# Attention stage: scores one head pair ahead in two slots, keys, queries and outputs turned by DMA

## The chip, the cores and the metric

The kernel runs on all 8 cores of one Trainium2 chip, the same program on each, with one sequence of a batch of 8 per core. The metric is device time of the slowest core in microseconds (us), as the median of runs. Each core has five engines with queues of their own, which wait for each other by semaphores: TensorE (matmul; PE in the rows), VectorE (DVE), ScalarE (ACT), GpSimd (POOL), and SyncE (SP), which here only issues DMAs.

## What is computed

A sandwich of two layers: an RWKV attention with two layer norms, then a two-layer transformer (`DEPTH = 2`) with local attention, between norms. Only the local attention of the transformer's layers is touched. Cut to that:

```python
def local_attention(q, k, v):                   # 8 heads of 64, window of 512
    ...
    sim = jnp.einsum('bhwid,bhwjd->bhwij', bq, bk)
    mask = (i < j) | (i > j + WINDOW) | (j == -1)
    sim = jnp.where(mask, -jnp.finfo(sim.dtype).max, sim)
    attn = jax.nn.softmax(sim, axis=-1)
    out = jnp.einsum('bhwij,bhwjd->bhwid', attn, bv)

def _layer(x, wqkv, qs, ksc, wo, lg, lb, w1, b1, w2, b2):
    h = shift_token(x)
    q, k, v = jnp.split(h @ wqkv, 3, axis=-1)
    ...
    q = l2norm(q) * qs
    k = l2norm(k) * ksc
    q, k = rotary_xpos(q, k)
    o = local_attention(q, k, v)
    x = x + o @ wo
    ...  # feed-forward part: norm, w1, gelu gate, w2, residual
```

## The kernel before

The program has an RWKV front end, then for each of two layers an attention stage and a feed-forward stage. A core's 2,048 rows are 16 tiles of 128 (`NT`). The attention stage is a loop of 16 iterations over these tiles, each over four pairs of heads (`hp`). Every engine has a program written out by hand in its own order; the order of the calls in `attn_pe`, `attn_v`, `attn_s`, `attn_g` and `attn_y` is the order on the engine, and `wait_ge` on another engine's counter is the only link. In iteration n:

- `qkv_pe` (L499) projects tile n+2 to queries, keys and values, 8 matmuls each. ScalarE squares queries and keys (`sq_s`) and copies the values to VR (`vr_s2`), VectorE multiplies by the rotation tables (`rope_v`, three operations each, T tiles) and sums the squares (`ss_v`), ScalarE makes 1/norm as Exp(-0.5 Ln) (`rn_s`), GpSimd adds the two rotated parts (`qkb_g`) and scales (`qkn_g`, to QKB).
- `qkt_pe` (L506) turns QKB of tile n+1 by eight transposes on TensorE, and ScalarE copies the result to QZ (queries, each head padded with zeros to 128 rows) and KR (a ring of eight key tiles) in three operations.
- `score_pe` (L544, masks L549) makes the scores of one pair, up to 5 key blocks of 128 for each of its two heads, 1,280 columns in three PSUM banks. Pairs 0, 1 and 2 use banks 0 to 2, pair 3 uses banks 3 to 5, which it shares with the projections. `max_v` (L1026) takes the negated maximum, `ex_s` (L1413) the exponential and, by a second instruction, its sum (SM).
- `ptr_pe` (L566) turns the probabilities of one head by up to five transposes into bank 6, one head at a time; ScalarE copies head 0 (`pt_s`, L1425) and VectorE head 1 (`pt_v`, L1038) to PTB. `pv_pe` (L584) multiplies them with VR, `on_v` divides by the sums into OTK, `ot_pe` turns that by four transposes, `of_s` copies it to OF, `wo_pe` (L621) multiplies with WOF, and `ya_v` (L1062) adds the result to the rows in YR.
- SyncE (`attn_y`) stores YR, waits for the store, refills YR, and turns the next input by a DMA transpose (`hq_y`, HQ from YT, eight 128x128 blocks). At the end of the stage it loads YL, the first rows of the feed-forward part; VectorE takes their statistics (`zs_v`, L1107) in iterations 14 and 15. GpSimd issues the loads of YT and of the feed-forward weights (`w1_g`).

## Time and profile before

| | us |
|---|---|
| median of 3 timed runs (2104.01 to 2105.4) | 2105.38 |
| profiled execution, slowest core | 2085.4 |
| its span, first to last instruction | 2083.9 |
| spans of the eight cores | 2076.2 to 2083.9 |
| busy: TensorE, VectorE, ScalarE, GpSimd | 1712.3, 1086.1, 926.7, 405.1 |

The profile's page splits the span by engine and by line. Its chain of work that ended last runs through TensorE for 64% of the span, VectorE for 14% and ScalarE for 10%. Busy time of TensorE is by modelled ends of pipelined matmuls, so it doesn't say that the engine works at its peak. The mean granted clock is 0.92 to 0.93 of 2.4 GHz on every core. DMA engines are 16 for each core. The two attention stages are the stretches from 474 to 809 us and from about 1284 to 1617 us; the feed-forward stages, in which TensorE is busy all the time, lie behind them.

### The profile page before, as it was taken

How to read it: one execution, taken by the hardware profiler on the slowest of the kernel's cores; microseconds unless marked ns; L12 is line 12 of the kernel's file. 1: busy time of each engine (PE TensorE's matmuls, PEld its weight loads, DVE VectorE, ACT ScalarE, POOL GpSimd, SP SyncE). 2: the span in 40 equal slices, each digit the busy share in tenths (PEclk: the TensorE clock that was granted, in tenths of full speed). 3: DMA queues.
4: the chain of work that ended last, by engine and by line, in shares of the span. 5: the costliest groups of instructions: out<-in, count | busy, mean ns of one | idle time of the engine just before them, and what ended most of it. 6: DMA issues, size and time to landing. Idle time of an engine off the chain costs nothing.

```text
span 2083.9 us, 32050 instructions; the slowest of 8 cores (2076.2 to 2083.9 us)
## 1 busy us (share of the span) xinstructions
PE 1712.3 (82%) x10168; PEld 848.9 (41%) x10168; DVE 1086.1 (52%) x1576; ACT 926.7 (44%) x1743; POOL 405.1 (19%) x428
## 2 busy tenths in 40 slices
...
GB/s 189 88 21 36 77 45 76 100 204 89 142 116 124 102 137 94 89 122 1 105 18 82 31 130 121 104 114 113 107 109 115 182 57 87 31 112 10 110 13 61
DMA packets 115576, 190.75 MB, mean 92 GB/s; under 512 B 39890, under 2 KB 60882, under 8 KB 115412
## 3 DMA queue, kind: packets, MB, share of 16 engines
q1 hardware_dynamic: 77332, 129.35, 20.0%
q0 software_dynamic: 38080, 59.35, 18.4%
...
## 4 chain that ended last, share of the span: by engine, by line
PE 64%; DVE 14%; ACT 10%; issue 8%; DMA 2%; POOL 1%; DVEq 1%; ACTq 0%; POOLq 0%; SPq 0%
PE bg_l L727 15%; PE by_l L756 15%; PE ba_l L727 14%; PE psa_l L499 6%; PE psa_l L621 3%; PE psa_l L544 3%; DVE MX_l L1026 2%; ACT PRB_l L1413 2%; PE po L430 2%; DVE SS_l L1012 2%; PE pr L415 2%; ACT PTB_l L1425 1%; PE pk L415 1%; DMA YT_l<-ya 1%; PE psa_l L566 1%
## 5 line engine op out<-in xcount | busy, mean ns | idle before, releaser
L1160 DVE SCALAR_TENSOR_TENSOR HACT_l<-ba_l,SMW,GE_l 128x512 bf16<-128x512 f32 x168 | 126.2, 751 | 422.5 <-PE ba_l L727 401.4
L727 PE MATMUL bg_l<-HB_l,W1G_l 128*128 128x512 bf16 x1408 | 334.2, 380 | 0.0
L1514 ACT ACTIVATE GE_l<-bg_l,SMW 128x512 bf16<-128x512 f32 (+1 forms) x176 | 120.9, 687 | 450.0 <-PE bg_l L727 416.5
L727 PE MATMUL ba_l<-HB_l,W1G_l 128*128 128x512 bf16 x1344 | 317.5, 379 | 0.0
L756 PE MATMUL by_l<-W2P_l,HACT_l 128*128 128x512 bf16 x1408 | 307.3, 379 | 0.0
L499 PE MATMUL psa_l<-WQKV_l,HQ_l 128*128 128x512 bf16 x768 | 208.3, 423 | 5.2 <-DVE WR L800 3.7
L727 PEld LDWEIGHTS bg_l<-HB_l,W1G_l 128*128 128x128 bf16 x1408 | 138.3, 98 | 167.9 <-issue 4.0
L1026 DVE TENSOR_REDUCE MX_l<-psa_l 128x2 f32<-128x1280 f32 (+4 forms) x128 | 169.2, 1322 | 70.7 <-PE psa_l L549 40.3
L756 PEld LDWEIGHTS by_l<-W2P_l,HACT_l 128*128 128x128 bf16 x1408 | 137.3, 98 | 163.3
L1413 ACT ACTIVATE PRB_l<-psa_l,MX_l 128x640 bf16<-128x640 f32 (+4 forms) x256 | 183.9, 727 | 40.4 <-DVE MX_l L1026 35.9
L1773 POOL TENSOR_TENSOR YS_l<-YS_l,B2B_l 128x1024 f32<-128x1024 f32 x32 | 75.1, 2348 | 623.3 <-DMA YS_l<-yb 623.3
L727 PEld LDWEIGHTS ba_l<-HB_l,W1G_l 128*128 128x128 bf16 x1344 | 131.5, 98 | 158.6
L566 PE MATMUL psa_l<-CBF,PRB_l 128*128 128x128 bf16 x1120 | 108.4, 225 | 93.0 <-ACT PTB_l L1425 76.2
L430 PE MATMUL po<-WO,WKVR 128*128 128x512 bf16 x192 | 66.9, 525 | 106.2 <-DVE Z L800 78.2
L544 PE MATMUL psa_l<-KR_l,QZ_l 128*128 128x512 bf16 (+3 forms) x504 | 107.7, 299 | 53.0 <-ACT PRB_l L1413 28.7
L1177 DVE TENSOR_TENSOR YS_l<-YS_l,by_l 128x512 f32<-128x512 f32 x64 | 44.0, 687 | 175.8 <-PE by_l L756 174.2
L566 PEld LDWEIGHTS psa_l<-CBF,PRB_l 128*128 128x128 bf16 x1120 | 76.6, 100 | 141.2 <-issue 121.4
L499 PEld LDWEIGHTS psa_l<-WQKV_l,HQ_l 128*128 128x128 bf16 x768 | 76.9, 106 | 94.9 <-issue 37.3
L1715 POOL TENSOR_TENSOR T_l<-T_l 128x512 f32<-128x512 f32 x64 | 80.9, 1266 | 148.0 <-DVE T_l L1003 145.5
L1725 POOL TENSOR_TENSOR QKB_l<-T_l,RN_l 128x1024 bf16<-128x1024 f32 x32 | 60.7, 1898 | 244.6 <-ACT RN_l L1381 233.4
L1364 ACT ACTIVATE SQ_l<-psa_l 128x512 f32<-128x512 f32 x64 | 37.8, 596 | 141.8 <-PE psa_l L499 96.0
L1425 ACT ACTIVATE PTB_l<-psa_l 128x640 bf16<-128x640 bf16 (+4 forms) x128 | 81.4, 636 | 42.6 <-PE psa_l L566 38.5
(153 smaller groups left out, 2362.4 us busy)
## 6 DMA issues: line engine op xcount, KB each, us to landing
...
YL_l<-yb SPq DMA_DIRECT2D x64, 256.0 KB, 4.5
...
```

What stands on the lines that cost most here:

```text
L430: i = pe.matmul(po(g)[:, 512 * half:512 * half + 512], WKVR[:, bb % 2, kc, tc * 128:tc * 128 + 128], WO[:, kc, 512 * half:512 * half + 512 ...
L499: i = pe.matmul(R.qkv(n, w), R.HQ[:, n % 2, kc, :], R.WQKV[:, kc, 512 * w:512 * w + 512], start=(kc == 0), stop=(kc == CH - 1))
L544: i = pe.matmul(S[:, c0:c1], R.QZ[:, h, hp, n % 3, :], R.KR[:, hp, ch[i0][0]:ch[i0][0] + i1 - i0, :], start=True, stop=not masked)
L566: i = pe.transpose(R.ptr()[:, kk * 128:kk * 128 + 128], R.PRB[:, u % 2, h, kk * 128:kk * 128 + 128], cbf("ident"))
L727: i = pe.matmul(bank[:], R.W1G[j // 4][:, kc, s_ % 8 * 128: s_ % 8 * 128 + 128], R.HB[:, kc, :], start=(kc == 0), stop=(kc == CH - 1))
L756: i = pe.matmul(R.BY[half][:], R.HACT[:, j, tc * 128:tc * 128 + 128], R.W2P[:, j, half * 512:half * 512 + 512], start=(j == 0), stop=(j == ...
L1026: v.reduce_max(R.MX[:, u % 2, :], R.score(hp).rearrange("p (h k) -> p h k", h=2)[:, :, 0:nk], axis=AX.X, negate=True).then_inc(dve_done.se ...
L1160: v.scalar_tensor_tensor(R.HACT[pr, j, :], (R.BG if last else R.BA)[jp][pr, :], smw(f"b1i{l}")[pr, 2 * j:2 * j + 1], R.GE[pr, jp, :], ALU. ...
L1413: s.activation(R.PRB[:, u % 2, h, 0:nk], S[:, 640 * h:640 * h + nk], AF.Exp, bias=R.MX[:, u % 2, h:h + 1], accum_out=R.SM[:, n % 2, 2 * hp ...
L1425: s.activation(R.PTB[:, u % 2, 0, 0:nk], R.ptr()[:, 0:nk], AF.Copy).then_inc(act_done.sem, act_done.tick("pt", l, n, hp, 0))
L1514: s.activation(R.GE[po, jp, :], R.BG[jp][pi, :], AF.Gelu, bias=smw(f"b1i{l}")[pi, bc:bc + 1]).then_inc(act_done.sem, act_done.tick("gelu", ...
L1715: g.tensor_tensor(R.T1[:, p, ws], R.T1[:, p, ws], R.T2[:, p, ws], ALU.add).then_inc(pool_done.sem, pool_done.tick("ka", l, n, w))
```

## The change

- Scores: two slots of three banks (pairs 0 and 2, pairs 1 and 3). The score of the next pair is issued in the current pair, in two parts: part 0 holds head 0 and the first three blocks of head 1, part 1 the rest. The turned probabilities go to the first two banks of the pair's own slot, and PV goes to the third. Projections and WO use banks 6 and 7, and are cut into 4, 2 and 2 matmuls as filler (`fill_pe`).
- Sums: VR has a 65th column of ones for each head, so PV gives the sum. A new copy on ScalarE (`oc_s`) takes both heads' output and sum to OS; VectorE makes the reciprocal (`rc_v`); GpSimd scales to OTK (`on_g`).
- Queries, keys and outputs are scaled by GpSimd (queries in two operations, into a zero-padded QB; keys into KB) and turned by DMA transposes on SyncE (`qk_y`: 8 and 4 blocks; `of_y`: 4 blocks). The twelve transposes on TensorE in each iteration and ScalarE's four copies are gone, except for the last tile's output.
- VectorE's, ScalarE's, GpSimd's and SyncE's orders are written anew. The second half of a tile's addition to the residual is one iteration later.

```diff
-                self.SM = asb("SM", [128, 2, 8], F32)
+                self.OS = asb("OS", [128, 2, HEADS, DH + 1], F32)
...
-                self.QKB = asb("QKB", [128, 2, 1024], BF16)
+                self.QB = asb("QB", [128, 2, 1024], BF16)
+                self.KB = asb("KB", [128, 2, 512], BF16)
...
             def score(self, hp):
-                return self.PS[:, self.slot(hp):self.slot(hp) + 1280]
+                o = 1536 * (hp % 2)
+                return self.PS[:, o:o + 1280]
+
+            def turned(self, hp, h):
+                o = 1536 * (hp % 2) + 512 * h
+                return self.PS[:, o:o + 320].bitcast(BF16)
+
+            def opair(self, hp):
+                o = 1536 * (hp % 2) + 1280
+                return self.PS[:, o:o + 2 * DH + 2].rearrange("p (h d) -> p h d", h=2)
...
+                if n < 2:
+                    return self.bank(3 * n + i)
+                return self.bank(7 - (5 * (n - 2) + i) % 2)
+
+            def wo(self, n, half):
+                return self.bank(7 - (5 * (n + 1) + 3 + half) % 2)
...
+                elif n > 1:
+                    pe.wait_ge(act_done.sem, act_done.at("sq", l, n, 0))
+                    pe.wait_ge(dve_done.sem, dve_done.at("t2", l, n, 0))
...
+            u = 4 * n + hp
+            m, mp = (u - 2) // 4, (u - 2) % 4
+            if part == 0:
+                if hp == 0:
+                    pe.wait_ge(qk_in[l][n % 2], 32 * (n // 2 + 1))
+                if u >= 2:
+                    pe.wait_ge(act_done.sem, act_done.at("pt", l, m, mp, 0))
+                    pe.wait_ge(dve_done.sem, dve_done.at("pt", l, m, mp, 1))
...
-            i.then_inc(pe_done.sem, pe_done.tick("s", l, n, hp))
+            if part == (len(ch) > 3):
+                i.then_inc(pe_done.sem, pe_done.tick("s", l, n, hp))
...
             pe.wait_ge(act_done.sem, act_done.at("ex", l, n, hp, h))
-            if h:
-                pe.wait_ge(act_done.sem, act_done.at("pt", l, n, hp, 0))
-            elif u:
-                pe.wait_ge(dve_done.sem, dve_done.at("pt", l, (u - 1) // 4, (u - 1) % 4, 1))
-                if hp == 1 and n:
-                    pe.wait_ge(act_done.sem, act_done.at("of", l, n - 1))
             for kk in range(nk):
-                i = pe.transpose(R.ptr()[:, kk * 128:kk * 128 + 128],
+                i = pe.transpose(R.turned(hp, h)[:, kk * 128:kk * 128 + 128],
...
+        def fill_pe(pe, l, n, hp, part):
+            if hp < 3:
+                if n + 2 < NT:
+                    k0, k1 = ((0, 4), (4, 6), (6, 8))[part]
+                    qkv_pe(pe, l, n + 2, hp, k0, k1)
+            elif n:
+                if part == 0:
+                    wo_pe(pe, l, n - 1, 0)
+                else:
+                    wo_pe(pe, l, n - 1, 1, 2 * part - 2, 2 * part)
...
+            for u in range(4 * NT):
+                n, hp = u // 4, u % 4
+                n1, hp1 = (u + 1) // 4, (u + 1) % 4
+                if n1 < NT:
+                    score_pe(pe, l, n1, hp1, 0)
+                fill_pe(pe, l, n, hp, 0)
+                ptr_pe(pe, l, n, hp, 0)
+                if n1 < NT:
+                    score_pe(pe, l, n1, hp1, 1)
+                fill_pe(pe, l, n, hp, 1)
+                ptr_pe(pe, l, n, hp, 1)
+                fill_pe(pe, l, n, hp, 2)
+                if u + 1 == 4 * NT:
                     zt_pe(pe, l, 0, 0)
-                ptr_pe(pe, l, n, 3, 1)
-            pv_pe(pe, l, NT - 1, 3)
+                pv_pe(pe, l, n, hp)
...
+        def rc_v(v, l, n):
+            R = A[l]
+            v.wait_ge(act_done.sem, act_done.at("oc", l, n, 3))
...
             for n in range(NT):
                 ahead = n + 2 < NT
+                max_v(v, l, n, 1)
+                pt_v(v, l, n, 0)
+                if n:
+                    rc_v(v, l, n - 1)
+                if n > 1:
+                    ya_v(v, l, n - 2, 1)
+                if not ahead:
+                    zs_v(v, l, 0, n + 2 - NT)
+                max_v(v, l, n, 2)
+                pt_v(v, l, n, 1)
                 if ahead:
-                    rope_v(v, l, n + 2, 0)
-                max_v(v, l, n, 1)
-                if n:
-                    on_v(v, l, n - 1)
-                if ahead:
-                    rope_v(v, l, n + 2, 1)
-                else:
-                    zs_v(v, l, 0, n + 2 - NT)
-                pt_v(v, l, n, 0)
-                max_v(v, l, n, 2)
-                if n:
-                    ya_v(v, l, n - 1, 0)
-                    ya_v(v, l, n - 1, 1)
-                pt_v(v, l, n, 1)
+                    cos_v(v, l, n + 2, 0)
+                    sin_v(v, l, n + 2, 0)
                 max_v(v, l, n, 3)
                 pt_v(v, l, n, 2)
                 if ahead:
-                    ss_v(v, l, n + 2)
-                if not ahead:
+                    cos_v(v, l, n + 2, 1)
+                    sin_v(v, l, n + 2, 1)
+                else:
                     zn_v(v, l, 0, n + 2 - NT)
                 if n + 1 < NT:
                     max_v(v, l, n + 1, 0)
-                else:
-                    hb_v(v, l, 0, 0)
                 pt_v(v, l, n, 3)
-            on_v(v, l, NT - 1)
+                if n:
+                    ya_v(v, l, n - 1, 0)
+                if ahead:
+                    ss_v(v, l, n + 2)
+            ya_v(v, l, NT - 2, 1)
+            hb_v(v, l, 0, 0)
+            rc_v(v, l, NT - 1)
             hb_v(v, l, 0, 1)
             ya_v(v, l, NT - 1, 0)
             ya_v(v, l, NT - 1, 1)
...
+        def oc_s(s, l, n, hp):
+            R = A[l]
+            s.wait_ge(pe_done.sem, pe_done.at("pv", l, n, hp))
+            if n >= 2 and hp == 0:
+                s.wait_ge(pool_done.sem, pool_done.at("on", l, n - 2))
+            s.activation(R.OS[:, n % 2, 2 * hp:2 * hp + 2, :], R.opair(hp), AF.Copy
+                         ).then_inc(act_done.sem, act_done.tick("oc", l, n, hp))
...
+            for e in range(2):
+                g.tensor_tensor(
+                    R.QB[:, p, :].rearrange("p (i e d) -> p i e d", i=4, e=4)[:, :, 3 * e, :],
+                    R.T1[:, p, 0:512].rearrange("p (i e d) -> p i e d", i=4, e=2)[:, :, e, :],
+                    R.RN[:, n % 4, 0:8].rearrange("p (i e) -> p i e", e=2)[:, :, e:e + 1]
+                    .to_broadcast([128, 4, 64]),
+                    ALU.mult).then_inc(pool_done.sem, pool_done.tick())
+            g.tensor_tensor(R.KB[:, p, :].rearrange("p (h d) -> p h d", h=8),
+                            R.T1[:, p, 512:1024].rearrange("p (h d) -> p h d", h=8),
+                            R.RN[:, n % 4, 8:16].unsqueeze(2).to_broadcast([128, 8, 64]),
                             ALU.mult
                             ).then_inc(pool_done.sem, pool_done.tick("qn", l, n))
...
+        def on_g(g, l, n):
+            R = A[l]
+            if n >= 2:
+                g.wait_ge(of_in[l][n % 2], 16 * (n // 2))
+            g.wait_ge(dve_done.sem, dve_done.at("rc", l, n))
+            g.tensor_tensor(R.OTK[:, n % 2, :].rearrange("p (h d) -> p h d", h=8),
+                            R.OS[:, n % 2, :, 0:DH],
+                            R.RC[:, n % 2, :].unsqueeze(2).to_broadcast([128, 8, DH]),
+                            ALU.mult
+                            ).then_inc(pool_done.sem, pool_done.tick("on", l, n))
...
+                if n:
+                    if 1 < n + 1 < NT:
+                        qkn_g(g, l, n + 1)
+                    on_g(g, l, n - 1)
...
                 if n in (2, 5, 8, 11):
                     w1_g(g, l, n // 3)
+            on_g(g, l, NT - 1)
             g.wait_ge(pe_done.sem, pe_done.at("gv", l, NT - 1))
             w1_g(g, l, 4)
             w1_g(g, l, 5)
...
+        def qk_y(y, l, n):
+            R = A[l]
+            y.wait_ge(pool_done.sem, pool_done.at("qn", l, n))
+            if n >= 3:
+                y.wait_ge(pe_done.sem, pe_done.at("s", l, n - 3, 3))
+            y.dma_start_transpose(out=R.QZ[:, n % 3, :, :], in_=R.QB[:, n % 2, :]
+                                  ).then_inc(qk_in[l][n % 2], 16)
+            y.dma_start_transpose(out=R.KR[:, :, n % RING, :], in_=R.KB[:, n % 2, :]
+                                  ).then_inc(qk_in[l][n % 2], 16)
+
+        def of_y(y, l, n):
+            R = A[l]
+            y.wait_ge(pool_done.sem, pool_done.at("on", l, n))
+            if n >= 2:
+                y.wait_ge(pe_done.sem, pe_done.at("wo", l, n - 2, 1))
+            y.dma_start_transpose(out=R.OF[:, n % 2, :, :], in_=R.OTK[:, n % 2, :]
+                                  ).then_inc(of_in[l][n % 2], 16)
...
-                elif n == NT - 2:
-                    yl_y(y, l, 0, 2, 4)
+            for n in range(NT + 1):
+                if 2 <= n + 1 < NT:
+                    qk_y(y, l, n + 1)
+                if 1 <= n < NT:
+                    of_y(y, l, n - 1)
                 if n + 4 < NT:
                     hq_y(y, l, n + 4)
-                y.wait_ge(dve_done.sem, dve_done.at("ya", l, n, 1))
-                y.dma_start(out=yb_h[1 + n * 128:1 + n * 128 + 128, :],
-                            in_=R.YR[:, n % 3, :]
-                            ).then_inc(ya_out[l][n % 3], 16)
-                if n + 3 < NT:
-                    yr_y(y, l, n + 3)
+                if n % 4 == 0 and n and n // 4 + 1 < NF:
+                    rt_y(y, l, n // 4 + 1)
+                if n == NT - 2:
+                    yl_y(y, l, 0, 0, 2)
+                elif n == NT - 1:
+                    yl_y(y, l, 0, 2, 4)
+                if n:
+                    y.wait_ge(dve_done.sem, dve_done.at("ya", l, n - 1, 1))
+                    y.dma_start(out=yb_h[1 + (n - 1) * 128:1 + (n - 1) * 128 + 128, :],
+                                in_=R.YR[:, (n - 1) % 3, :]
+                                ).then_inc(ya_out[l][(n - 1) % 3], 16)
+                    if n + 2 < NT:
+                        yr_y(y, l, n + 2)
```

On TensorE, in the middle of an iteration with five key blocks (L566/L567 turn probabilities, L544/L550 and L549/L555 are scores and masks, L499/L514 projections, L584/L581 PV). Before, around the turns of pair 2:

```order
L566 MATMUL psa_l<-CBF,PRB_l 128x128 [waits act_done,dve_done]
L566 MATMUL psa_l<-CBF,PRB_l 128x128 x4
L584 MATMUL psa_l<-VR_l,PTB_l 128x64 [waits act_done]
L584 MATMUL psa_l<-VR_l,PTB_l 128x64 x4
L584 MATMUL psa_l<-VR_l,PTB_l 128x64 [waits dve_done]
L584 MATMUL psa_l<-VR_l,PTB_l 128x64 x4
L566 MATMUL psa_l<-CBF,PRB_l 128x128 [waits act_done]
L566 MATMUL psa_l<-CBF,PRB_l 128x128 x4
L544 MATMUL psa_l<-KR_l,QZ_l 128x512 [waits act_done]
```

and after, from the first turn of a pair to its PV:

```order
L567 MATMUL psa_l<-CBF,PRB_l 128x128 [waits act_done]
L567 MATMUL psa_l<-CBF,PRB_l 128x128 x4
L550 MATMUL psa_l<-KR_l,QZ_l 128x256 [waits act_done]
L555 MATMUL psa_l<-CBF 128x128
L514 MATMUL psa_l<-WQKV_l,HQ_l 128x512 x2
L567 MATMUL psa_l<-CBF,PRB_l 128x128 [waits act_done]
L567 MATMUL psa_l<-CBF,PRB_l 128x128 x4
L514 MATMUL psa_l<-WQKV_l,HQ_l 128x512 x2
L581 MATMUL psa_l<-VR_l,PTB_l 128x65 [waits act_done]
L581 MATMUL psa_l<-VR_l,PTB_l 128x65 x4
L581 MATMUL psa_l<-VR_l,PTB_l 128x65 [waits dve_done]
L581 MATMUL psa_l<-VR_l,PTB_l 128x65 x4
```

PV now stands behind both turns of its own pair, with its copies as waits, where before it was the PV of the pair before.

On VectorE, from the maximum of the first pair of iteration 14 (MX maximum, PTB copy of turned probabilities, RC reciprocal, YR addition to the residual, BS and MV statistics of YL). Before:

```order
L1026 TENSOR_REDUCE MX_l<-psa_l 128x2 [waits pe_done,act_done,dve_done]
L1046 RECIPROCAL RC_l<-SM_l 128x8 [waits act_done,dve_done]
L1050 TENSOR_TENSOR OTK_l<-psa_l,RC_l 128x512 [waits pe_done,dve_done]
L1107 BN_STATS BS_l<-YL_l 128x6 [waits yl00_in,dve_done]
L1107 BN_STATS BS_l<-YL_l 128x6 [waits dve_done]
L1110 BN_AGGR MV_l<-BS_l 128x2 [waits dve_done]
L1107 BN_STATS BS_l<-YL_l 128x6 [waits yl01_in,dve_done]
L1107 BN_STATS BS_l<-YL_l 128x6 [waits dve_done]
L1110 BN_AGGR MV_l<-BS_l 128x2 [waits dve_done]
L1038 COPY PTB_l<-psa_l 128x640 [waits pe_done]
L1026 TENSOR_REDUCE MX_l<-psa_l 128x2 [waits pe_done,act_done,dve_done]
```

and after, from the maximum before it on:

```order
L1012 TENSOR_REDUCE MX_l<-psa_l 128x2 [waits pe_done,act_done,dve_done]
L1024 COPY PTB_l<-psa_l 128x640 [waits pe_done]
L1032 RECIPROCAL RC_l<-OS_l 128x8 [waits act_done,pool_done]
L1041 TENSOR_TENSOR YR_l<-YR_l,psa_l 128x512 [waits pe_done]
L1090 BN_STATS BS_l<-YL_l 128x6 [waits yl00_in,dve_done]
L1090 BN_STATS BS_l<-YL_l 128x6 [waits dve_done]
L1093 BN_AGGR MV_l<-BS_l 128x2 [waits dve_done]
L1090 BN_STATS BS_l<-YL_l 128x6 [waits yl01_in,dve_done]
L1090 BN_STATS BS_l<-YL_l 128x6 [waits dve_done]
L1093 BN_AGGR MV_l<-BS_l 128x2 [waits dve_done]
L1012 TENSOR_REDUCE MX_l<-psa_l 128x2 [waits pe_done,act_done,dve_done]
L1024 COPY PTB_l<-psa_l 128x640 [waits pe_done]
```

The copy follows the maximum of the next pair, and the statistics of YL now follow the addition of tile 12.

On SyncE, the stores (yb<-YR_l) of tiles 11 and 12 and what follows, before:

```order
L1900 DMA yb<-YR_l 128x1024 [waits dve_done]
L1863 DMA YR_l<-ya 128x1024 [waits y0_2_out,ya02_out]
L1900 DMA yb<-YR_l 128x1024 [waits dve_done]
L1863 DMA YR_l<-ya 128x1024 [waits y0_3_out,ya00_out]
L1919 DMA YL_l<-yb 128x512 [waits zero_out,dve_done,ya00_out]
L1922 DMA YL_l<-yb 128x512
L1919 DMA YL_l<-yb 128x512 [waits ya01_out]
L1922 DMA YL_l<-yb 128x512
```

and after, from the store of tile 12 on:

```order
L1910 DMA yb<-YR_l 128x1024 [waits dve_done]
L1863 DMA YR_l<-ya 128x1024 [waits y0_3_out,ya00_out]
L1845 DMA_TRANSPOSE QZ_l<-QB_l 128x8x128 [waits pool_done,pe_done]
L1847 DMA_TRANSPOSE KR_l<-KB_l 128x4x128
L1855 DMA_TRANSPOSE OF_l<-OTK_l 128x4x128 [waits pool_done,pe_done]
L1929 DMA YL_l<-yb 128x512 [waits zero_out,dve_done,ya00_out]
L1932 DMA YL_l<-yb 128x512
L1929 DMA YL_l<-yb 128x512 [waits ya01_out]
L1932 DMA YL_l<-yb 128x512
```

Three transposes now stand between the refill of YR and the loads of YL.

## Rows read from the trace of the kernel before

**Rows 1.** Busy time by stretch: us; PE, PEld, DVE, ACT, POOL (instructions); clock; DMA share.

```profile
549.00:568.70 19.70, 15.36 (x153) 9.37 (x154) 13.80 (x21) 13.45 (x29) 5.57 (x6) 1.00 0.55 142
...
775.20:798.60 23.40, 14.34 (x132) 10.07 (x133) 14.43 (x22) 10.41 (x23) 0.00 (x0) 0.67 0.23 76
```

**Rows 2.** Timeline of TensorE: start, length us, line, operation, [idle before it].

```profile
473.98 0.27 PE L544 MATMUL psa_l<-KR_l,QZ_l 128*128 128x128 bf16 x1 [4.98 <-POOL QKB_l L1725]
...
549.21 1.89 PE L499 MATMUL psa_l<-WQKV_l,HQ_l 128*128 128x512 bf16 x8
...
552.21 1.89 PE L499 MATMUL psa_l<-WQKV_l,HQ_l 128*128 128x512 bf16 x8
553.93 0.44 PE L566 MATMUL psa_l<-CBF,PRB_l 128*128 128x128 bf16 x5
...
562.55 0.38 PE L544 MATMUL psa_l<-KR_l,QZ_l 128*128 128x512 bf16 x1 [0.47 <-DVE YR_l L1062]
...
563.25 0.22 PE L549 MATMUL psa_l<-CBF 128*128 128x128 bf16 x1
...
754.57 0.58 PE L544 MATMUL psa_l<-KR_l,QZ_l 128*128 128x512 bf16 x1 [1.43 <-ACT PRB_l L1413]
...
809.11 2.57 PE L727 MATMUL bg_l<-HB_l,W1G_l 128*128 128x512 bf16 x8
```

**Rows 3.** Timeline of VectorE in iterations 4 and 5.

```profile
561.61 0.69 DVE L1062 TENSOR_TENSOR YR_l<-YR_l,psa_l 128x512 f32<-128x512 f32 x1 [0.46 <-PE psa_l L621]
...
563.72 1.49 DVE L1026 TENSOR_REDUCE MX_l<-psa_l 128x2 f32<-128x1280 f32 x1 [0.97 <-PE psa_l L549]
565.37 0.49 DVE L1038 COPY PTB_l<-psa_l 128x640 bf16<-128x640 bf16 x1 [0.16 <-PE psa_l L566]
565.78 1.21 DVE L1012 TENSOR_REDUCE SS_l<-SQ_l 128x16 f32<-128x1024 f32 x1
...
571.73 0.69 DVE L998 TENSOR_TENSOR T_l<-psa_l,RT_l 128x512 f32<-128x512 f32 x1 [1.91 <-ACT SQ_l L1364]
...
573.00 1.48 DVE L1026 TENSOR_REDUCE MX_l<-psa_l 128x2 f32<-128x1280 f32 x1
574.40 0.19 DVE L1046 RECIPROCAL RC_l<-SM_l 128x8 f32<-128x8 f32 x1
```

**Rows 4.** Timeline of SyncE's queue: a usual and a late store and transpose.

```profile
562.38 0.33 SPq L1900 DMA_DIRECT2D yb<-YR_l  x1
...
565.56 1.43 SPq L1855 DMA_TRANSPOSE HQ_l<-YT_l  x1
...
603.54 0.32 SPq L1900 DMA_DIRECT2D yb<-YR_l  x1
...
608.79 1.23 SPq L1855 DMA_TRANSPOSE HQ_l<-YT_l  x1
```

**Rows 5.** DMA: landing of HQ's transposes, and issues between 480 and 800 us.

```profile
DMA to landing us min/median/max: 3.1/5.1/14.0
...
YL_l<-yb SPq DMA_DIRECT2D x8, 256.0 KB, 5.7
```

**Rows 6.** Timeline of VectorE in iteration 14: statistics of YL, and what follows.

```profile
758.97 1.49 DVE L1107 BATCH_NORM_STATS2 BS_l<-YL_l 128x6 f32<-128x512 f32 x2
...
762.63 0.49 DVE L1038 COPY PTB_l<-psa_l 128x640 bf16<-128x640 bf16 x1
```

**Rows 7.** The page, costliest groups: GpSimd's scaling of queries and keys.

```profile
L1725 POOL TENSOR_TENSOR QKB_l<-T_l,RN_l 128x1024 bf16<-128x1024 f32 x32 | 60.7, 1898 | 244.6 <-ACT RN_l L1381 233.4
```

**Rows 8.** A stretch of the feed-forward part, W2's first use, last weight load's landing.

```profile
858.00:868.00 10.00, 10.00 (x48) 4.51 (x47) 5.33 (x9) 2.06 (x3) 0.00 (x0) 1.00 0.01 2
...
L756 PE MATMUL by_l<-W2P_l,HACT_l x1408: 379/379/379, 884.0 to 2072.6; 128*128 128x512 bf16 x176
...
W1G_l<-w1i POOLq DMA_DIRECT2D x1, 768.0 KB, 22.5
```

351 lines of the change are left out of this document (128 added, 223 removed).

## Prediction

> **What bounds the kernel now.** I read the busy times by stretch first, then the timelines of TensorE, VectorE and SyncE over one iteration, then the page's groups. Work differs before and after only in the two attention stages; the first is the stretch from the first score (473.98) to the first matmul of the feed-forward part (809.11) [rows 2], 335 us, and the second is alike. In a steady iteration TensorE is busy 15.36 of 19.70 us at full clock, and VectorE 13.80 [rows 1]: neither is full. What sets the pace is the hand-over from engine to engine, since the score of pairs 0, 1 and 2 shares one slot and waits for the exponentials of the pair before. Ten iterations (4 to 13) last from 549.21 to 754.57 [rows 2], 20.5 us each, because every second or third one holds a stretch at half clock. The last two run at 0.67 of full clock [rows 1].
>
> **Prices, from rows.** Eight projection matmuls (4,096 columns) take 553.93 - 552.21 = 1.72 us [rows 2], so 0.42 ns a column at full clock. From the start of the last mask matmul (563.25) to the start of the maximum that waits for it (563.72) it is 0.47 [rows 2, 3]. A maximum over 1,280 lets the next operation start after 1.40 (573.00 to 574.40); the copy of the turned probabilities takes 0.49, and lets the next start after 0.41 (565.37, 565.78); the three rotation multiplies take 1.27 (571.73 to 573.00) and 0.08 for the drain [rows 3]. An addition that ends at 561.61 + 0.69 = 562.30 lets TensorE start at 562.55, so 0.25 [rows 2, 3].
>
> **The steady iteration after.** The change gives the score of pair u+1 its own slot, and it is issued while pair u is turned. But VectorE's order is maximum of u+1, then copy of u, and TensorE's is: rest of the score u+1, two projections, second turn, two projections, first half of PV(u), then the half that waits for that copy. Call the first matmul of the rest of the score 0. Its last mask matmul starts at 0.11; the maximum starts at 0.58; the copy at 1.98 and ends at 2.47; TensorE goes on at 2.72, having run out of work at 0.16 + 0.43 + 0.27 + 0.43 + 0.14 = 1.43. So 1.3 us of TensorE are lost in each pair. Then come half of PV (325 columns, 0.14), the score of u+2 up to its third block (1,408 columns, 0.59), four projections (0.86), the turn (0.27), and the loop closes: 4.58 us a pair, 18.3 for four. In pairs 2 and 3 the filler needs the bank that the rotation reads, and the rotation stands behind the copy: 1.98 + 0.41 + 1.35 + 0.25 = 3.99 against an arrival at 3.45, 0.54 each. In pair 1 the reciprocal and the addition (0.29 + 0.69) give 3.62, 0.17. Sum 18.3 + 1.08 + 0.17 = 19.6 us, against 19.70 now. The twelve transposes of TensorE that leave (0.65 us), the three copies of ScalarE and the scaling of VectorE buy nothing in this loop: ScalarE's new copy of two 65-column outputs lies at 3.2 to 3.5 and is wanted at 4.6.
>
> **What hides the transposes by DMA.** The pace before depended on no DMA; now keys and queries do. SyncE stores the rows that VectorE adds in pair 1 (3.37), waits for that store before it refills them, and only then reaches the transpose: 3.18 us after the store (562.38 to 565.56) [rows 4], so at 6.6. The three scalings on GpSimd start at 3.0 and take about 2.2 (estimate from 1.90 for 1,024 columns in one piece [rows 7]; 1.9 to 2.9 as bounds), so they are hidden by 1.2. The query transpose holds SyncE for 1.23, and the key transpose, half of it, would land at 12.4 with the median landing of 5.1 us for eight blocks (3.1 to 14.0) [rows 5]. The score of the next iteration's first pair wants it at 4.75 + 5.12 + 2.86 = 12.7. So it just fits, with 0.3 to spare. Three stores of twelve come 2.1 us late or more (603.54 to 608.79 is 5.25 instead of 3.18) [rows 4], beside a weight load; each then costs 1.8, 5 us a stage. With 2 us of half clock after such stalls ten iterations cost 196 + 5 + 2 = 203 against 205.4: **-2.4 us**. Outputs, turned too, are wanted at 13.9 and come at 12 to 13.5: hidden.
>
> **Rule and row on the transposes.** Eight blocks by DMA land in 5.1 us at the median, and at 3.1 alone [rows 5]. The Trainium skill (VectorE: DVE Perf Modes, The three transpose paths, and its Rules for kernel authors) gives 1309 ns for one 128x128 block by DMA and 390 ns on TensorE, and advises TensorE wherever its PSUM output will do, which speaks against this change. Taken as a rate, it would put eight blocks at 10.5 us; the trace disagrees, 5.1. It is one side of rival 5 below.
>
> **Start of a stage.** The first score now waits for two transposes in place of eight on TensorE and three copies: 468.3 + 1.23 + 4.5 = 474.0, and the third projection's input is queued behind them: +0.7. In iterations 0 to 2 (one to three key blocks) the score is complete before the filler, so the maximum no longer delays the copy. Iteration 0 then costs its 24 projections, 5.2 us at full and 10.3 at half clock (I take 7.9) and about 4.7 of small steps: 12.6. In iterations 1 and 2 the keys' DMA ends the wait: projection 2.7, square and rsqrt until 3.8, scaling 6.2, landing 12.0, then the rest of the pair at half clock and the next pair, 4.5: 16.5 and 16.9. Iteration 3 has a loop of 4.0: 18.4. Sum 64.4 + 0.7 = 65.1, where before 549.21 - 473.98 = 75.2 [rows 2]: **-10.1 us** (bounds -14 and -5).
>
> **End of a stage.** The second half of each addition of the residual moves one iteration on, and SyncE's queue hangs on it. So the loads of YL (the feed-forward part's first rows) are issued in iteration 14, behind the store, the refill and three transposes, at 9.2 after its pair 0, and VectorE's statistics on them stand at 3.4 in the same iteration. Before they were loaded an iteration ahead. With 5.7 us to landing [rows 5] the first tile is there at 15, the second at 16; the statistics take 762.63 - 758.97 = 3.66 [rows 6] and end at 19.1; the maximum of pair 2, and with it everything, waits for 19.1 instead of 4.3. With the rest of the iteration at half clock it takes 34 us. In iteration 15 loads are issued at 5.1 to 6.0, statistics end at 14.9: 35 us until the feed-forward part. Together 70 with the 0.9 ahead of pair 0's mark, against 809.11 - 754.57 = 54.5 [rows 2]: **+15 us** (bounds: landing in 4 us and full clock +7; landing in 8 us +20).
>
> **Edits with no price.** The ones column adds one column to 64 in PV (0.4 ns each). The front end's memsets move behind three loads, in a gap. The last two weight loads are issued only after the last output is scaled. Before, all loads are over by 858 (DMA share 0.01 after it) [rows 8], while W2 is wanted at 884.0 [rows 8]; 22.5 us more for those two [rows 8] still end by 881. That cover is thin: without it each us late costs one.
>
> **Sum.** Per stage -10.1 - 2.4 + 15 = +2.5; two stages +5. The profiled execution is 2085.4 us, of which 2083.9 are its span; it becomes 2090. The median of the timed runs, 2105.38, is 20.0 above the profiled one, and I keep that: **2110 us**, by my bounds 2098 to 2124. In effect the change does not do what it says: scores are computed a pair ahead, but the copy behind the maximum gives the lead back.
>
> **Rivals.** (1) Faster: every cover holds, no half clock in the middle (10 x 19.6 = 196, -9), start -13, end +8: -14 a stage, 2077. For it: TensorE's gaps are even, and the sparse stretch that preceded half clock is gone. (2) Much faster: the copy does not close the loop, because VectorE or the wait is quicker than the rows say. Then TensorE's own work bounds, 13.3 us an iteration, or 15.5 with the waits for transposes: 20 x 4.5 is -90, 2015. Against it: each term is a row. (3) Slower: transposes queue behind one another, 2 us later in each of 26 iterations than the 5.1 of [rows 5] allows, 1.7 x 26 = 44 on top: 2154. It decides from 0.3 us late. For it: three more an iteration on one queue, and one landing of 14.0. (4) Slower: the gap of 1.3 in each pair brings half clock into every iteration, 1.6 us x 20 = 32 on top: 2142. (5) Much slower: every transpose lands as late as the slowest row, 14.0 [rows 5], 8.9 after the median, so 8.6 x 26 = 224 on top, 2334. The median speaks against it: 0.02. (The rule of VectorE: DVE Perf Modes in the Trainium skill points the same way: by its figure the keys would come 5.4 us late, an estimate of about 2245.)
>
> **Chances and range.** The forecast has 0.40 (slower 0.27, same 0.10, faster 0.03), (1) 0.27 (faster 0.23, same 0.04), (2) 0.08, (3) 0.14, (4) 0.09, (5) 0.02. A measurement of this kernel tells 0.2%, 4 us, from no change. Faster 0.34, same 0.14, slower 0.52. The range leaves out (2), (5), and the outer parts of (1) and (3): 2070 to 2160.
>
> **What would show it.** Right: in the profile after, TensorE's largest wait in the stage is PV for the copy by VectorE, some 1.2 us in each of about 90 pairs; pairs follow at 4.6 and iterations at 19.6; two waits of VectorE for YL, some 11 and 7 us a stage; the first three iterations under 17 us. Wrong: PV waits for ScalarE or not at all; the score of pair 0 waits for DMA in most iterations (rival 3); a granted clock under 0.95 in the middle (rival 4); W2 landing after the first feed-forward block's first part has ended.

## The result

The changed kernel takes 2177.4 us (2173.8 to 2179.6) against 2104.82 for the kernel before: a ratio of **1.0343** [1.0323, 1.0363], 72 us slower. The forecast was 2110, with a range of 2070 to 2160: the side was right, the size not, and the range did not hold it. The side is worth little: slower had a chance of 0.52, and the +5 came from -10.1 and +15 that nearly cancelled. Times and ratios here are of fast runs; in some executions of either kernel the cores of a die show a lower granted clock and take some per cent longer, and those are left out.

The profiled execution is 92.0 us longer in span (2175.9 against 2083.9). By stage, on the slowest core of each:

| | before | after | difference |
|---|---|---|---|
| start to first score | 474.0 | 486.2 | +12.2 |
| first score to feed-forward part, layer 0 | 335.1 | 377.0 | +41.9 |
| the same, layer 1 | 333.1 | 371.8 | +38.7 |
| the rest (feed-forward parts) | 941.7 | 940.9 | -0.8 |

The first line is the front end, which the change hardly touches. The granted clock differs there: 0.83 over the first 470 us before, 0.78 after. A later run of the kernel before, with nothing changed but how its weight loads are cut (e8), had 0.76 on its slowest core and its first score at 493.6, with both stages at 335.3 and 333.6 and a span of 2104.7; its core 7, at 0.84, had a span of 2078.8 in the same execution. So the 20 us between the profiled execution of before and the median are a well-clocked front end. Set against e8's profile, the one after is 7.4 us shorter at the front and 80 us longer in the two stages, which with 1.3 us less in the rest gives 71, against 72 in the timed runs. What the change costs is the two stages.

### The profile page after: what moved, and what is told of

Its sections match the earlier page's. It is cut to its first block, busy times and chain, and to the rows that moved or that the text cites. A ratio compares the mean times of both kernels' runs of the same rounds, so it can differ in the third digit from the quotient of the medians.

```text
span 2175.9 us, 31191 instructions; the slowest of 8 cores (2155.4 to 2175.9 us)
## 1 busy us (share of the span) xinstructions
PE 1723.2 (79%) x9792; PEld 850.2 (39%) x9792; DVE 1054.2 (48%) x1544; ACT 870.6 (40%) x1489; POOL 440.5 (20%) x526
## 3 DMA queue, kind: packets, MB, share of 16 engines
q0 software_dynamic: 38080, 59.35, 18.3%
## 4 chain that ended last, share of the span: by engine, by line
PE 60%; DMA 12%; DVE 11%; issue 7%; ACT 5%; SPq 3%; POOL 1%; DVEq 1%; POOLq 0%; ACTq 0%
PE by_l L736 14%; PE bg_l L707 14%; PE ba_l L707 13%; DMA KR_l<-KB_l 5%; DMA yb<-YR_l 5%; PE pr L421 4%; PE psa_l L514 3%; PE psa_l L615 3%; PE po L436 3%; PE psa_l L550 2%; PE pk L421 2%; DVE MX_l L1012 2%; SPq L1845 1%; DVE PTB_l L1024 1%; PE psa_l L567 1%
## 5 line engine op out<-in xcount | busy, mean ns | idle before, releaser
L514 PE MATMUL psa_l<-WQKV_l,HQ_l 128*128 128x512 bf16 x768 | 218.6, 398 | 15.7 <-DVE T_l L989 9.1
L1754 POOL TENSOR_TENSOR YS_l<-YS_l,B2B_l 128x1024 f32<-128x1024 f32 x32 | 75.2, 2349 | 624.9 <-DMA YS_l<-yb 624.9
L550 PE MATMUL psa_l<-KR_l,QZ_l 128*128 128x512 bf16 (+3 forms) x504 | 127.4, 314 | 89.5 <-DMA KR_l<-KB_l 85.7
L707 PEld LDWEIGHTS ba_l<-HB_l,W1G_l 128*128 128x128 bf16 x1344 | 131.5, 98 | 158.6
L581 PE MATMUL psa_l<-VR_l,PTB_l 128*128 128x65 bf16 x1120 | 76.8, 196 | 146.9 <-DVE PTB_l L1024 115.6
L581 PEld LDWEIGHTS psa_l<-VR_l,PTB_l 128*128 128x128 bf16 x1120 | 59.8, 99 | 191.2 <-issue 182.4
L567 PEld LDWEIGHTS psa_l<-CBF,PRB_l 128*128 128x128 bf16 x1120 | 92.9, 108 | 71.7 <-issue 35.7
L567 PE MATMUL psa_l<-CBF,PRB_l 128*128 128x128 bf16 x1120 | 116.5, 236 | 1.4 <-ACT PRB_l L1377 0.7
L615 PE MATMUL psa_l<-WOF_l,OF_l 128*128 128x512 bf16 x256 | 99.7, 510 | 5.9 <-DMA OF_l<-OTK_l 2.6
## 6 DMA issues: line engine op xcount, KB each, us to landing
W1G_l<-w1i POOLq DMA_DIRECT2D x10, 2048.0 KB, 19.9
```

What stands on the lines that cost most here:

```text
L514: i = pe.matmul(R.qkv(n, w), R.HQ[:, n % 2, kc, :], R.WQKV[:, kc, 512 * w:512 * w + 512], start=(kc == 0), stop=(kc == CH - 1))
L550: i = pe.matmul(S[:, c0:c1], R.QZ[:, n % 3, 2 * hp + h, :], R.KR[:, hp, ch[i0][0]:ch[i0][0] + i1 - i0, :], start=True, stop=not masked)
L567: i = pe.transpose(R.turned(hp, h)[:, kk * 128:kk * 128 + 128], R.PRB[:, u % 2, h, kk * 128:kk * 128 + 128], cbf("ident"))
L581: i = pe.matmul(R.opair(hp)[:, h, :], R.PTB[:, hp % 2, h, kk * 128:kk * 128 + 128], R.VR[:, ch[kk][0], 2 * hp + h, :], start=(kk == 0), st ...
L615: i = pe.matmul(R.wo(n, half), R.OF[:, n % 2, kc, :], R.WOF[:, kc, half * 512:half * 512 + 512], start=(kc == 0), stop=(kc == 3))
L707: i = pe.matmul(bank[:], R.W1G[j // 4][:, kc, s_ % 8 * 128: s_ % 8 * 128 + 128], R.HB[:, kc, :], start=(kc == 0), stop=(kc == CH - 1))
```

## The profile after

What TensorE waited for from 470 to 860 us of the changed kernel (us, times, longest):

```profile
PE psa_l L581 <- DVE PTB_l L1024: 55.7, 38, 14.8
PE psa_l L550 <- DMA KR_l<-KB_l: 40.8, 11, 5.8
PE psa_l L581 <- DVE RC_l L1032: 13.4, 14, 1.3
```

The first and third are the forecast's own wait, PV for VectorE's copy (RC is the operation just behind that copy), with two long ones among them, 14.85 and 9.14 us, at the end of the stage. The second has no counterpart before: the score waits for the turned keys. The timeline of TensorE, only rows that waited (start, length, ..., [idle before, and for what]):

```profile
747.59 0.32 PE L581 MATMUL psa_l<-VR_l,PTB_l 128*128 128x65 bf16 x5 [0.98 <-DVE PTB_l L1024]
752.17 0.31 PE L581 MATMUL psa_l<-VR_l,PTB_l 128*128 128x65 bf16 x5 [0.98 <-DVE RC_l L1032]
756.75 0.31 PE L581 MATMUL psa_l<-VR_l,PTB_l 128*128 128x65 bf16 x5 [0.99 <-DVE PTB_l L1024]
761.76 0.31 PE L581 MATMUL psa_l<-VR_l,PTB_l 128*128 128x65 bf16 x5 [0.98 <-DVE PTB_l L1024]
766.08 0.58 PE L550 MATMUL psa_l<-KR_l,QZ_l 128*128 128x512 bf16 x1 [4.01 <-DMA KR_l<-KB_l]
```

The pairs follow at 4.58, 4.58 and 5.01 us, and then comes a wait of 4.0. Busy time by stretch (columns as in [rows 1]): an iteration that waits for no DMA, one that does, and the last two:

```profile
721.71:741.68 19.97, 14.64 (x153) 9.82 (x154) 12.96 (x20) 12.35 (x22) 5.89 (x7) 1.00 0.36 90
675.67:700.91 25.24, 16.29 (x149) 10.42 (x149) 12.65 (x19) 11.78 (x21) 9.17 (x9) 0.86 1.00 178
788.15:812.00 23.85, 9.44 (x87) 6.07 (x87) 9.04 (x14) 5.95 (x11) 3.47 (x5) 0.74 0.36 110
812.00:840.00 28.00, 14.11 (x120) 9.63 (x120) 14.28 (x22) 10.27 (x19) 1.04 (x1) 0.62 0.19 62
```

**Why the keys come late.** SyncE's queue, a usual iteration and one beside a weight load, to set against [rows 4]:

```profile
711.92 0.32 SPq L1910 DMA_DIRECT2D yb<-YR_l  x1
714.63 0.32 SPq L1863 DMA_DIRECT2D YR_l<-ya  x1
715.10 1.22 SPq L1845 DMA_TRANSPOSE QZ_l<-QB_l  x1
716.37 1.53 SPq L1847 DMA_TRANSPOSE KR_l<-KB_l  x1
...
752.77 0.32 SPq L1910 DMA_DIRECT2D yb<-YR_l  x1
760.38 0.32 SPq L1863 DMA_DIRECT2D YR_l<-ya  x1
760.85 1.29 SPq L1845 DMA_TRANSPOSE QZ_l<-QB_l  x1
762.19 1.25 SPq L1847 DMA_TRANSPOSE KR_l<-KB_l  x1
763.62 1.17 SPq L1855 DMA_TRANSPOSE OF_l<-OTK_l  x1
```

GpSimd had issued a weight load ten us ahead of the second store:

```profile
742.71 0.94 POOL L1746 DMA_DIRECT2D W1G_l<-w1i  x1
```

The refill of the residual's rows waits for the landing of the store, 2.7 us in the first case and 7.6 in the second, and both transposes stand behind it. Counted as in [rows 4], from store to first transpose, that is 3.18 and 8.08 us. In the four iterations of a stage with a weight load it is 8.1 to 8.5, where the late row of [rows 4] has 5.25. The trace before had a worse one, which the prediction did not use, 6.78 us from store to refill:

```profile
543.26 0.33 SPq L1900 DMA_DIRECT2D yb<-YR_l  x1
550.04 0.32 SPq L1863 DMA_DIRECT2D YR_l<-ya  x1
```

Before, a load was issued 12 to 13.5 us ahead of the store and landed in 15.6 at the median; now it is issued 10 to 12 ahead and lands in 19.9 (four loads from 500 to 800 us). That the store is later because the load is nearer is likely, but not shown by itself.

The late store is only half of it. From issue to landing the middle ten iterations show (times, median us):

```profile
QZ_l<-QB_l SPq DMA_TRANSPOSE x10, 5.4
KR_l<-KB_l SPq DMA_TRANSPOSE x10, 5.2
HQ_l<-YT_l SPq DMA_TRANSPOSE x8, 3.2
```

Of the 35.9 us that TensorE waits for keys in iterations 3 to 14, the four iterations with a weight load have 20.5 (5.83, 5.18, 5.47, 4.01); their keys land in 3.5 to 4.7. The other six have 15.4, with store to transpose at 3.2 to 3.8 in five of them, and their keys take 5.4 to 7.9 to land. In the two without a wait they took 5.0 and 3.8.

**The end of the stage.** VectorE in iteration 14 (against [rows 6]), then the copy's consumer on TensorE:

```profile
797.11 0.64 DVE L1041 TENSOR_TENSOR YR_l<-YR_l,psa_l 128x512 f32<-128x512 f32 x1
808.89 1.49 DVE L1090 BATCH_NORM_STATS2 BS_l<-YL_l 128x6 f32<-128x512 f32 x2 [11.14 <-DMA YL_l<-yb]
...
812.63 1.49 DVE L1012 TENSOR_REDUCE MX_l<-psa_l 128x2 f32<-128x1280 f32 x1
814.04 0.48 DVE L1024 COPY PTB_l<-psa_l 128x640 bf16<-128x640 bf16 x1
```

```profile
814.66 0.43 PE L581 MATMUL psa_l<-VR_l,PTB_l 128*128 128x65 bf16 x5 [14.85 <-DVE PTB_l L1024]
```

SyncE issued the first load of YL at 805.19, behind store, refill and three transposes, as foreseen.

## The experiments

Twelve kernels, all but e8 derived from the changed one. Ratios of e11 and e12 rest on two runs each, the others on three or more. "Stage" is first score to feed-forward part in layer 0, "ten" the time from the store of tile 2 to that of tile 12 (of tiles 3 and 13 in the kernel before), both on the slowest core; ratios are to runs of the kernel before on the same chip.

| | ratio | stage | ten |
|---|---|---|---|
| before | 1 | 335.1 | 206.2 |
| changed | 1.0343 [1.0323, 1.0363] | 377.0 | 229.4 |
| e1 old keys | 1.0306 [1.0259, 1.0352] | 367.4 | 221.2 |
| e2 refill behind | 1.0136 [1.0074, 1.0198] | 357.1 | 212.9 |
| e3 YL earlier | 1.0150 [1.0067, 1.0232] | 354.7 | 227.1 |
| e4 copy before maximum | 1.0483 [1.0391, 1.0575] | 390.2 | 241.6 |
| e5 old keys and outputs | 1.0086 [1.0056, 1.0117] | 343.5 | 196.2 |
| e6 loads in thirds | 1.0226 [1.0197, 1.0255] | 357.1 | 213.7 |
| e7 e2 + e3 + e6 | 0.9872 [0.9845, 0.9899] | 323.4 | 199.3 |
| e8 before, loads in thirds | 1.0032 [1.0004, 1.0061] | 335.3 | 206.3 |
| e9 copies on ScalarE | 1.0279 [1.0242, 1.0316] | 370.0 | 225.3 |
| e10 e7 + e9 | 0.9775 [0.9756, 0.9794] | 308.5 | 187.4 |
| e11 e7 + norm earlier | 0.9803 [0.9779, 0.9827] | 311.4 | 192.8 |
| e12 e7 + e9 + norm earlier | **0.9624** [0.9601, 0.9647] | 295.6 | 179.1 |

### e1 and e5: who waits for the transposes

```diff
-            ch = window(n)
+            q = n - 1 if n > 4 else n
+            ch = window(q)
...
-                    pe.wait_ge(qk_in[l][n % 2], 32 * (n // 2 + 1))
+                    pe.wait_ge(qk_in[l][q % 2], 32 * (q // 2 + 1))
```

The edit also reads that tile's buffer of queries, and SyncE waits for the scores of tile n-2 in place of n-3 before it overwrites one.

> From iteration 5 on the scores read the queries and keys that were turned an iteration earlier (so the numbers are not the reference's); every transpose is still issued and moved, only nobody waits for the newest one. Theory A, late transposes: the score's waits for the keys, some 26 us in iterations 5 to 14 of a stage, go, and with them most of the half clock that follows (some 8): iterations of 19.6 to 20 us, clock near 1.0 in the middle, 60 us less, about 2117. Theory B, the gap of 1.0 us in every pair brings the half clock: the clock stays at 0.93 or below and iterations at 21, some 45 less, about 2132. Theory C, the traffic of the transposes costs by slowing the stores and refills that others wait for: another wait of the same size takes their place, under 15 less.

Measured 2171.3 us, ratio 1.0306: 8 us less. Theory A as I had put it fell, and C seemed to hold, until the waits of TensorE from 560 to 790 were read:

```profile
PE psa_l L582 <- DVE PTB_l L1025: 24.6, 26, 1.0
PE psa_l L616 <- DMA OF_l<-OTK_l: 23.8, 8, 5.4
```

The keys' wait is gone, and 23.8 us went to the turned outputs, which stand third on the same queue and are wanted a few matmuls later. It isn't the keys alone that are late, but what the queue brings. So e5 lets the output projection, too, read what was turned an iteration earlier (the same edit on the outputs' wait and buffer, from iteration 4 on, with SyncE's own wait one tile later too):

> As the first experiment, and the output projection too reads outputs that were turned an iteration earlier (from iteration 4 on): all three transposes are still issued and moved, and nobody on TensorE waits for the newest of any. Theory A, amended after the first experiment (its waits went from the keys to the outputs, which stand behind the keys on the same queue): now iterations take 19.6 to 20 us at a clock near 1.0, 55 to 65 us less than the changed kernel, about 2117. Theory C (contention, another wait of the same size takes their place): under 15 less, above 2160.

Measured 2119.8 us, 1.0086. Ten iterations take 196.2 us, 19.6 each, with all the DMA traffic still there:

```profile
565.89:762.14 196.25, 148.97 (x1460) 94.94 (x1457) 126.36 (x190) 117.27 (x211) 71.34 (x78) 0.98 0.69 136
```

What TensorE still waits for in these 196 us, the two largest rows:

```profile
PE psa_l L582 <- DVE PTB_l L1026: 28.9, 29, 1.3
PE psa_l L582 <- DVE RC_l L1034: 10.2, 10, 1.4
```

This shows three things. Waiting for transposes costs 54 us (1.0343 to 1.0086). The traffic itself adds nothing that can be seen in these iterations: seven of the ten take 19.3 us, as the one undisturbed iteration of the changed kernel does (19.34). And the clock is at 0.98, where it is 0.90 in the changed kernel, though every pair still has its gap of 1 us, so those gaps do not bring half clock (theory B, rival 4); the DMA stalls do, or something that went with them. What e5 still loses lies outside the ten iterations, where its stage is 18.3 us longer than before's (147.2 against 128.9).

### e2: the queue

```diff
+                if 2 <= n < NT - 1:
+                    yr_y(y, l, n + 1)
                 if n % 4 == 0 and n and n // 4 + 1 < NF:
...
-                    if n + 2 < NT:
-                        yr_y(y, l, n + 2)
```

> SyncE issues the refill of the residual's rows behind the transposes instead of ahead of them, so that the transposes no longer stand behind the landing of the store. Theory A1, the queue: beside a weight load the store took 7.6 to 8.0 us to let the transposes go, else about 3; they are now issued when GpSimd is done, 5.5 us earlier in four iterations of a stage and 1.7 earlier in the others: 29 us of waiting a stage less and some half clock, 60 in all, about 2115. Theory A2, the DMA engines themselves are taken (by the weight load and the store): the transposes land as much later after their issue as they are issued earlier, 0 to 15 us less, 2162 to 2177.

Measured 2135.2, 1.0136: 2.1 of the 3.4% come back, which lies between the two theories. It is theory A1 in the iterations without a weight load: their stores follow at 19.40, 19.43, 19.66, 19.29, 19.29, 19.28 us, and there is no wait for a DMA. In those with one it is 24 to 28 still, and SyncE's queue tells why:

```profile
578.71 0.32 SPq L1912 DMA_DIRECT2D yb<-YR_l  x1
580.73 1.24 SPq L1845 DMA_TRANSPOSE QZ_l<-QB_l  x1
582.01 1.26 SPq L1847 DMA_TRANSPOSE KR_l<-KB_l  x1
...
598.14 0.32 SPq L1912 DMA_DIRECT2D yb<-YR_l  x1
600.16 1.53 SPq L1845 DMA_TRANSPOSE QZ_l<-QB_l  x1
601.74 8.14 SPq L1847 DMA_TRANSPOSE KR_l<-KB_l  x1
610.02 1.19 SPq L1855 DMA_TRANSPOSE OF_l<-OTK_l  x1
```

The issue of one transpose holds the queue for 8.14 us in place of 1.26, beside the load issued at 590.16. What was issued from 590 to 620 us landed after (us, last number):

```profile
W1G_l<-w1i POOLq DMA_DIRECT2D x1, 2048.0 KB, 21.8
yb<-YR_l SPq DMA_DIRECT2D x1, 512.0 KB, 10.9
QZ_l<-QB_l SPq DMA_TRANSPOSE x1, 14.1
KR_l<-KB_l SPq DMA_TRANSPOSE x1, 13.0
```

So A2 holds there. The queries' transpose was issued in 1.53 us and still landed after 14.1, behind a store that took 10.9; that the keys' issue was held as well is a second form of the same lateness. It is no longer the wait for the store that keeps the transposes back, but their own time to landing.

### e6 and e8: the weight loads

```diff
-                if n in (2, 5, 8, 11):
-                    w1_g(g, l, n // 3)
+                if 2 <= n < 14:
+                    w1_part_g(g, l, (n - 2) // 3, (n - 2) % 3)
```

> The changed kernel with each of the four weight loads of 2 MB cut into thirds, one third an iteration, nothing else. Theory D, the weight load is what makes the store and the transposes behind it late: the store's landing stays at 3 us in every iteration, the keys' wait falls from 5.5 to about 2.5 in four iterations of a stage but is a little longer in the others: 15 to 30 us less, about 2155. If the lateness is the queue's alone, the bytes being the same: no change, 2177.

> The kernel before with its weight loads in thirds, as a control for the candidate. Nobody on TensorE waits for a DMA in its stages, so the loads are hidden either way: within 4 us of 2105. If weight loads also cost the kernel before (its stores late beside them): up to 10 less.

Measured 2148.8 (1.0226) on the changed kernel and 2106.9 (1.0032) on the one before. The same edit gives 25 us where transposes are waited for and nothing where they are not, so the loads' harm reaches TensorE by the transposes. Waits for keys of 2.2 to 3.9 us remain in six iterations from 4 on; in e7, which moves the refill too, one of 2.1 is left from iteration 4 on.

### e3: the end of the stage

```diff
-                if n == NT - 2:
+                if n == NT - 3:
                     yl_y(y, l, 0, 0, 2)
-                elif n == NT - 1:
+                elif n == NT - 2:
                     yl_y(y, l, 0, 2, 4)
```

> The loads of YL are issued one step earlier in SyncE's order (tiles 0 and 1 behind the transposes of iteration 13, tiles 2 and 3 in 14). If the end of the stage is long because VectorE's statistics wait for them with the copy behind, the wait of 14.8 us in iteration 14 falls under 3 and the one of iteration 15 too: 12 to 18 us a stage, about 2145. If the end is long for another reason (half clock, the chain of the last output), under 5 in all, 2172 to 2177.

Measured 2139.9, 1.0150: 1.9% back, some 40 us, a little more than expected. TensorE's longest wait for the copy falls from 14.8 to 3.8, layer 0's stage by 22 us, while ten iterations in the middle stay at 227.1.

### e4 and e9: the copy behind the maximum

```diff
-                max_v(v, l, n, 1)
                 pt_v(v, l, n, 0)
+                max_v(v, l, n, 1)
...
```

The same is done for the other three pairs.

> VectorE copies the turned probabilities of a pair ahead of the next pair's maximum, instead of behind it. If the loop is the one of the prediction (the copy stands behind the maximum), PV no longer waits for the copy and the pair takes 4.3 us in place of 4.58; the keys still come by the same queue, whose start hangs on pair 1, so only about a third of it shows, 7 to 20 us, about 2165. The rival: the maximum comes 1 us later, the exponentials with it, and the first turn waits for ScalarE as long as PV waited for VectorE: no change, 2177, or up to 10 more.

Measured 2202.7, 1.0483: slower, by more than the rival allowed. PV waits less for the copy (0.24 a pair in place of 0.98), but the maximum and all that stands behind it come later. Waits of TensorE from 560 to 800:

```profile
PE psa_l L550 <- DMA KR_l<-KB_l: 18.2, 4, 6.6
PE psa_l L514 <- DVE YR_l L1041: 17.0, 16, 1.2
PE psa_l L514 <- DVE T_l L989: 17.0, 10, 1.9
PE psa_l L581 <- DVE PTB_l L1024: 9.3, 39, 0.6
PE psa_l L514 <- ACT PRB_l L1377: 3.8, 3, 1.3
```

The keys' wait is 8 us smaller (26.4 before the edit), as a slower loop gives them more time. The filler needs the two banks that the rotation and the residual's addition read, and these stand behind the maximum too. The copy has to leave VectorE, not to change places on it. In e9 ScalarE makes both copies:

```diff
-                pt_v(v, l, n, 0)
...
-                    pt_s(s, l, n, hp)
+                    pt_s(s, l, n, hp, 0)
+                    pt_s(s, l, n, hp, 1)
```

> The changed kernel with both copies of the turned probabilities on ScalarE, so that none stands behind VectorE's maximum. Theory E (the step of the prediction: the copy behind the maximum gives back the lead): PV's wait of 0.98 us a pair goes, pairs take 3.8 us while no DMA is waited for; but the keys still come 12.4 us after pair 1, so most of it turns into a longer wait for them: 10 to 25 us less than the changed kernel, about 2160. Rival: ScalarE (11.8 of 19.6 us busy, then 14.3) becomes late with the exponentials: no change or slower, 2177 to 2200.

Measured 2142.3, 1.0279, by the ratios 13 us less than the changed kernel. From 555 to 782 us TensorE waits:

```profile
PE psa_l L550 <- DMA KR_l<-KB_l: 37.2, 8, 7.9
PE psa_l L581 <- ACT PTB_l L1384: 15.1, 37, 0.4
```

PV's wait falls to 0.4 at the longest, and the keys' wait grows from 26.4 to 37.2 us (8 times in both): as expected, much of what the loop gives is waited for at the DMA. The one iteration that waits for nothing takes 17.35 us between stores, where it took 19.34.

### e7 and e10 to e12: a version that beats both

> Three edits together: refill behind the transposes, YL one step earlier, weight loads in thirds. With the refill alone the iterations without a weight load took 19.3 to 19.7 us and the four with one 24 to 28. If thirds take that away, all ten iterations take 19.6 and the end is 14 us shorter: 2177 - 42 (refill) - 36 (YL) - 30 to 50 (4 to 6 us in eight iterations, and half clock after them) = 2050 to 2070, faster than before. If the thirds only spread the lateness (0.3 us of slack in each iteration): 2177 - 78 = 2099 or a little above.

Measured 2074.7, 0.9872: faster than before by 1.3%, though not quite within the 2050 to 2070 expected. The three edits alone give 2.1, 1.9 and 1.2%, 5.2 in sum, together 4.7: they are nearly independent. Ten iterations: 199.3 us.

> The candidate (refill behind the transposes, YL earlier, loads in thirds; 2074.7) with both copies on ScalarE. By the DMA chain (keys 12.4 us after pair 1, then 2.9 and one pair of 3.8) an iteration can't fall under 19.1: 5 to 20 us less, 2055 to 2070. If the keys land earlier than that, iterations of 16 to 17 and about 2015.

> The candidate with the keys' and queries' inverse norm on ScalarE ahead of the copy of pair 0 in place of behind it and the square, so that GpSimd scales and SyncE turns them 1.5 us earlier. In the candidate the outputs were waited for 1.3 us in some iterations and the keys 2 to 4 in the first: 5 to 15 us less, about 2065. If the norm's input isn't there yet, it holds up the copy and nothing comes of it: 2070 to 2080.

> Both of the last two edits on the candidate. If the copy and the DMA chain are the only two that hold the iteration, both shorter now: pairs of 3.8 to 4.0, iterations of 16.5 to 17.5, 40 to 60 us less, 2015 to 2035. If something else is just behind (ScalarE's exponentials, the rotation that reads the filler's bank): under 25 less, 2050 to 2075.

e11 moves the inverse norm (rn_s) ahead of the copy of pair 0 on ScalarE. Measured 2041.0 (0.9775), 2046.3 (0.9803) and 2008.9 (0.9624); the chip of these runs has the kernel before at 2087, so the ratios count. By the ratios the two edits are worth 1.0 and 0.7% alone and 2.5% together, but e7's ratio comes from another chip. In the profiled stages of layer 0 they are worth 14.8, 12.0 and together 27.8 us, so nearly additive. For e10 the bound of 19.1 an iteration was wrong: the mean is 18.7 and the undisturbed ones take 17.4, so the keys already landed earlier than 12.4 us after pair 1, which was the chain with the refill ahead of them. e12's time fits the forecast for two chains, 2015 to 2035: its ratio on 2105 is 2026, and its undisturbed iterations take 17.4. The best one is **3.8% faster** than before:

```profile
545.53:724.63 179.10, 147.14 (x1429) 93.63 (x1454) 110.48 (x150) 135.84 (x250) 73.99 (x83) 0.99 0.81 156
```

TensorE is busy 147 of 179 us, where it was 158.6 of 206.2 before.

## Why the prediction was right and wrong, step by step

**The loop of the steady iteration: right.** 4.58 us a pair was measured at 4.58, with the rotation 5.01 for 5.12, and an iteration without a DMA wait, 19.6 forecast, takes 19.3 (19.34 in the changed kernel, 19.3 to 19.7 in e2). PV waits for VectorE's copy 0.98 us instead of 1.3. e9 shows that this copy gives back the lead, as said: without it such an iteration takes 17.35.

**The transposes' cover: wrong, and this is the step that failed.** The prediction let the keys land at 12.4 against 12.7 wanted, with three late stores of twelve at 1.8 us each: 5 us a stage. Measured were waits in ten of the twelve iterations from 3 to 14, 35.9 us in all (40.8 less the 4.9 ahead of the first score), and half clock after them. Two terms of that sum were too small. The first is the late store: it was taken at 5.25 us to the transpose, three times; beside a weight load it is 8.1 to 8.5 now, four times, and a row of 6.78 to the refill stood in the trace before. The second is the landing of the keys. The sum allows 4.6 us for it (12.4 less 6.6 and 1.23), on the ground that they are half the blocks of a transpose that landed in 5.1; they took 5.2 at the median of ten and 7.9 at the most, with no less time for half the blocks. With a slack of 0.3 us no term of the chain could be off; a cover so thin is no cover, and rival 3 had to carry more of the chance. In place of -2.4 us for iterations 4 to 13 it is +25.0 (230.33 against 205.36).

**The start: wrong by the same step.** -10.1 was forecast, +2.4 measured (563.80 - 486.23 = 77.6, against 75.2). The waits for the keys of iterations 3 and 4, 3.7 and 5.8 us, stand in it and had no price; they are 9.6 of the 12.5 us. The first score came as said: 19.0 us after the first projection, against 20.2 before.

**The end: right.** +15 was forecast; from 794.13 to 863.2 are 69.1 us, against 54.5: +14.6. VectorE's waits for YL were put at some 11 and 7 us and are 11.14 and 6.01. e3 shows the cause.

**Covers that held.** W2's loads are issued at 864.0 and land within 56 us, ahead of their first use at 938.0. The outputs' transposes were called hidden (12 to 13.5 against 13.9). They were in layer 0, but only behind the keys' wait: e1 uncovered 23.8 us.

**The offset to the median: kept without a reason, and harmless.** It is the clock of the front end in one execution, as the first section shows, and no property of the kernel. But a forecast of the median needs it, and it explains none of the miss: median against median, +5 was forecast and +72 measured.

**The rivals.** Rival 3 named the wait (transposes late, from 0.3 us on) at 0.14, and its price, 44 us, was too small: 2 us late in each of 26 iterations. Measured in layer 0 are waits of 3.6 us in ten of twelve iterations, 36 us in one stage alone, the clock besides. Rival 4 (half clock by the gaps) is refuted by e5, rival 2 by the measured loop. (Its saving of 4.5 us an iteration is not the difference of its own terms either: 19.6 less 15.5 is 4.1.) Rival 5 is not what happened: in the middle no transpose of keys took over 7.9 us to land. The Trainium skill (VectorE: DVE Perf Modes, Rules for kernel authors) advises turning on TensorE. The result bears the advice out for the change as it was made: waits for DMA transposes are 54 of its 72 us. e12, which turns keys, queries and outputs by DMA too, beats the kernel before by 3.8%, by other edits as well. The Trainium skill's 1309 ns a block (VectorE: DVE Perf Modes, The three transpose paths), taken as a rate, would be 5.2 us for four blocks and 10.5 for eight, by estimate. The four of the keys do land in 5.2, but the eight of the queries in 5.4 and those of HQ in 3.2, so these rows show no rate by the block.
